# Layer 0 of a two-layer graph network: messages from a per-node table, 125 edges at a time

**Trace summary.** The page is one execution under the profiler, slowest core; times in us unless marked ns, Lnnn a source line. Parts: engine busy times, 40 slices in busy tenths (PEclk is TensorE's granted clock), DMA queues, the critical chain, the costliest instruction groups (busy, mean ns, idle before and its releaser), DMA issues. The chain is left out here.

```text
span 2065.4 us, 45175 instructions
## 1 busy us (share of the span) xinstructions
PE 1874.1 (91%) x12850; PEld 1397.8 (68%) x12851; DVE 1688.8 (82%) x1936; ACT 1296.9 (63%) x1885; POOL 768.8 (37%) x517
## 2 busy tenths in 40 slices
PE   0899999999998999999999995999999999999774
PEld 0455555555555999999999994666666666666674
DVE  4799999999998999999999984777777777677695
ACT  1444444444445999999999982666666666666662
POOL 0334444433331000000000004888888888888100
PEclk9999999999998999999999996999999999999655
DMA  5333333333331000000000003444444443444000
GB/s 157 112 108 112 112 112 110 112 112 107 111 109 31 1 0 0 0 0 0 0 0 0 0 0 73 95 93 94 95 95 95 94 94 91 95 95 95 3 0 9
DMA packets 116964, 135.34 MB, mean 66 GB/s; under 512 B 43663, under 2 KB 101527, under 8 KB 116934
## 3 DMA queue, kind: packets, MB, share of 16 engines
q1 hardware_dynamic: 96400, 123.40, 21.7%
q0 software_dynamic: 19200, 10.07, 3.5%
q10 hardware_dynamic: 1334, 1.51, 0.2%
HBM read 115.82 MB, written 18.63 MB: 65 GB/s over the span
## 5 line engine op out<-in xcount | busy, mean ns | idle before, releaser
L883 PE MATMUL src_sums_ps<-src_place,src_masked 125*128 125x400 f32 x3200 | 582.6, 344 | 5.7 <-DVE src_place L844 5.7
L883 PEld LDWEIGHTS src_sums_ps<-src_place,src_masked 125*128 125x128 f32 x3200 | 582.2, 189 | 6.5 <-DVE src_masked L837 6.4
L1150 DVE TENSOR_SCALAR pick_m<-index_m,node_id 128x1000 fp32r<-128x1000 int16 x550 | 424.9, 824 | 186.5 <-PE gather_ps_m L1283 174.5
L1129 POOL DMA_INDIRECT node_rows_m<-hidden_table,src_id_m x400 | 527.0, 1317 | 121.8 <-issue 116.3
L501 DVE TENSOR_TENSOR outer_m<-bond_ps_m,x_sb_m 128x1000 f32<-128x1000 f32 x400 | 470.3, 1197 | 55.6 <-PE turned_ps_m L600 46.2
L1283 PE MATMUL gather_ps_m<-pick_m,pair_parts 128*128 128x500 f32 x1300 | 392.2, 418 | 9.6 <-DVE pick_m L1150 9.6
L687 POOL TENSOR_TENSOR bond_m<-bond_whole_m,bond_m 64x1000 fp32r<-64x1000 f32 x100 | 233.2, 2332 | 350.1 <-ACT bond_m L548 350.1
L805 ACT ACTIVATE src_place<-node_iota,src_quarter_col 125x800 fp32r<-125x800 int16 x300 | 287.8, 960 | 54.3 <-PE src_sums_ps L883 54.1
L844 DVE TENSOR_SCALAR src_place<-node_iota,src_quarter_col 125x800 fp32r<-125x800 int16 x500 | 298.9, 631 | 10.6 <-PE src_sums_ps L883 3.3
L1283 PEld LDWEIGHTS gather_ps_m<-pick_m,pair_parts 128*128 128x128 f32 x1300 | 225.5, 192 | 97.1 <-issue 42.0
L644 PE MATMUL bond_ps_m<-bond_m,spread_bond_sb 128*128 128x500 f32 x800 | 274.4, 425 | 2.6 <-POOL bond_m L687 2.4
(11 more groups left out here) (136 smaller groups left out, 1714.9 us busy)
## 6 DMA issues: line engine op xcount, KB each, us to landing
index_m<-row_table SPq DMA_DIRECT2D x150, 250.0 KB, 3.3
gathered_m<-window_table SPq DMA_DIRECT2D x200, 64.0 KB, 1.8
bond_whole_m<-bond_rows SPq DMA_DIRECT2D x200, 62.5 KB, 2.4
bond_parts_dram<-bond_m SPq DMA_DIRECT2D x100, 125.0 KB, 3.0
bond_m<-bond_parts_dram SPq DMA_DIRECT2D x100, 125.0 KB
bond_m<-bond_parts_dram SPq DMA_DIRECT2D x200, 62.5 KB
mask_m<-half_table SPq DMA_DIRECT2D x100, 125.0 KB, 2.8
node_rows_m<-hidden_table,src_id_m POOLq DMA_INDIRECT x400
```

The costliest lines, as they stand in the source:

```text
L883: last = nc.tensor.matmul(sums_ps[:, a, b, 0:HALF_QUARTER], masked[:, slot, t, 2 * a:2 * a + 2, :].rearrange("p q c -> p (q c)"), place[:, ...
L1129: pool.indirect_dma_start(node_rows[:, slot, t, :], None, hidden_table, bass.IndirectOffsetOnAxis(src_id[:, at:at + 1], 0)).then_inc(rows_ ...
L1150: nc.vector.tensor_scalar(pick[:, pick_slot(h), :], index[:, slot, :], node_id[:, h:h + 1], None, ALU.is_equal).then_inc(pick_ready, 1)
```

**Timings so far.**

| what | value |
|---|---|
| time, median of 3 runs | 2068.19 us (2066.51 to 2069.87) |
| profiled execution | 2067.22 us, span 2065.4 us |
| PE busy | 1874.1 us (91%) |
| DVE busy | 1688.8 us (82%) |
| ACT busy | 1296.9 us (63%) |
| POOL busy | 768.8 us (37%) |
| DMA | 135.34 MB, 66 GB/s over the span |

**Reference program.**

```python
# x (3125, 32); src, dst (100000,), sorted by dst; edge_attr_16 (100000, 16)
# layer 0: per edge a 32x32 matrix from its 16 bond features, applied to its dst node's row
edge_mats = (bond_features @ kernel + bias).reshape(e, d, d)
neighbors = atom_features[pair_indices[:, 1]]              # pair = (src, dst)
transformed = einsum('eij,ej->ei', edge_mats, neighbors)
s0 = segment_sum(transformed, pair_indices[:, 0], num_segments=n_atoms)
x = layernorm(x + s0)
# layer 1: per edge relu([x[src], ex] @ W1.T + b1), mean over dst, relu(z @ W2.T + b2)
x = layernorm(x + layer1(x))
```

**Change tried.** Preparation: instead of the window table it computes, for every node n, 17 rows of 32: the node's row multiplied by each of the 16 kernel slices, and by the bias (25 x 2 matmuls, ScalarE copies, five stores; 7.0 MB in DRAM). It also finds the lowest dst of each piece of 125 edges, and splits the bond rows of the first eight turns on tiles of 128 partitions.
Message stage: a piece of 125 edges shares 256 table rows (two chunks of 128 partitions, so up to 15 nodes), loaded as 256 bytes a partition. TensorE spreads the bond features and a row of ones over the table rows of a chunk, one DVE operation a chunk compares the node and multiplies, and TensorE multiplies the table rows by the product, summing both chunks. Eight table loads a turn are issued by SyncE and ScalarE, four each, four turns deep. The remaining bond rows are split every fourth turn, eight segments of 500 columns on 128 partitions, and read back by the stage. The old far path stays as the other branch; the old near path goes.

```diff
+PIECE = EDGE_TILE
+PIECES = SUPER // PIECE
+CLOSE_CHUNKS = 2
+CLOSE_ROWS = CLOSE_CHUNKS * 128
+EARLY_SUPERS = 8
+BOND_SEGMENTS = 8
...
-    window_table = nc.dram_tensor("window_table", (TABLE_TILES * NODE_TILE, SPLIT * 128), F32, kind="Internal").ap()
+    edge_table = nc.dram_tensor("edge_table", (NODES * ROW, D), F32, kind="Internal").ap()
...
+                    for part in range(2):
+                        here = slice(part * ROW * D // 2, (part + 1) * ROW * D // 2)
+                        last = nc.tensor.matmul(edge_ps[:, h % EDGE_PS, part, 0:ROW * D // 2], x_cols_sb[rows, h * NODE_TILE:(h + 1) * NODE_TILE],
+                                                node_kernel_sb[rows, here], start=True, stop=True)
+                    last.then_inc(edge_made, 1)
...
+                    nc.scalar.activation(edge_rows[:, h, :].rearrange("p (a r) -> p a r", a=2), edge_ps[:, h % EDGE_PS, :, 0:ROW * D // 2],
+                                         ACT.Copy).then_inc(edge_copied, 1)
+                    if (h + 1) % STORE_TILES == 0:
+                        tiles = slice(h + 1 - STORE_TILES, h + 1)
+                        act.wait_ge(edge_copied, h + 1)
+                        act.dma_start(edge_table.rearrange("(h p r) d -> p h (r d)", p=NODE_TILE, r=ROW)[:, tiles, :], edge_rows[:, tiles, :]).then_inc(edge_stored, 16)
...
+        def load_rows(engine, s, slot, pieces):
+            first_rows = [engine.value_load(piece_first[0:1, bass.ds(s * PIECES + w, 1)], min_val=0, max_val=(N - 1) * ROW) for w in pieces]
+            for w, row in zip(pieces, first_rows):
+                engine.dma_start(table_rows[:, slot, w, :, :], edge_table[bass.ds(row, CLOSE_ROWS), :].rearrange("(p c) d -> p c d", c=CLOSE_CHUNKS)
+                                 ).then_inc(table_loaded[slot], 16)
+        def sync_close(sp):
+            def body(s, slot):
...
+                if not early(s, EARLY_SUPERS) and slot == 0:
+                    sp.wait_ge(chunk_stored, s * (32 // CHUNK_SUPERS) - 32 * (EARLY_SUPERS // CHUNK_SUPERS - 1))
+                if not early(s, TABLE_SLOTS):
+                    sp.wait_ge(spread_done, s * CLOSE_CHUNKS - (TABLE_SLOTS - 1) * CLOSE_CHUNKS)
+                for k, at in enumerate((start, second)):
+                    sp.dma_start(bonds[k * HALF_ROWS:k * HALF_ROWS + SPLIT * BOND, slot, :].bitcast(F32), bond_parts_dram[:, bass.ds(at, GROUP)]
+                                 ).then_inc(bond_loaded[slot], 16)
+                if not early(s, TABLE_SLOTS):
+                    sp.wait_ge(product_done, s * CLOSE_CHUNKS - (TABLE_SLOTS - 1) * CLOSE_CHUNKS)
+                sp.dma_start(near[:, slot, :], row_table[ROWS_DST_NEAR:ROWS_DST_NEAR + 1, bass.ds(start, SUPER)].partition_broadcast(128)).then_inc(index_loaded[slot], 16)
+                if not early(s, TABLE_SLOTS):
+                    sp.wait_ge(turned_done, s * CLOSE_CHUNKS - (TABLE_SLOTS - 1) * CLOSE_CHUNKS)
+                load_rows(sp, s, slot, SYNC_PIECES)
+        def vector_close(dve):
...
+                for c in range(CLOSE_CHUNKS):
+                    dve.wait_ge(spread_done, s * CLOSE_CHUNKS + c + 1)
+                    nc.vector.scalar_tensor_tensor(out=by_group(product[:, slot % 2, c, :]), in0=by_group(near[:, slot, :]), scalar=close_node[:, c:c + 1],
+                                                   in1=spread_ps[:, SUPER_GROUPS * c:SUPER_GROUPS * (c + 1), 0:GROUP],
+                                                   op0=ALU.is_equal, op1=ALU.mult).then_inc(product_done, 1)
+        def scalar_close(act):
...
+            def body(s, slot):
+                if not early(s, 2):
+                    copy_sent(s - 2, slot)
+                if not early(s, 1):
+                    copy_turned(s - 1, slot - 1)
+                if not (isinstance(s, int) and (s < 1 or s - 1 + TABLE_SLOTS >= SUPERS)):
+                    load_rows(act, s - 1 + TABLE_SLOTS, (slot - 1) % TABLE_SLOTS, SCALAR_PIECES)
+                if not (isinstance(s, int) and s >= BOND_CHUNKS * CHUNK_SUPERS):
+                    split_bonds(s, slot)
+        def tensor_close(pe):
+            def spread(s, slot, c):
+                for k in range(SUPER_GROUPS):
+                    rows = slice(k * HALF_ROWS, k * HALF_ROWS + BOND_ROWS)
+                    last = nc.tensor.matmul(spread_ps[:, SUPER_GROUPS * c + k, 0:GROUP], spread_close_sb[rows, c, :], bonds[rows, slot, :],
+                                            start=True, stop=True)
+                last.then_inc(spread_done, 1)
+            def turn(s, slot, c):
+                to = turn_bank(slot)[:, 0:SUPER_GROUPS * EDGE_TILE]
+                for j in range(2):
+                    for w in range(GROUP_TILES):
+                        q = w * 2 + j
+                        last = nc.tensor.matmul(to[w * D:(w + 1) * D, j * PIECE:(j + 1) * PIECE], table_rows[:, slot, q, c, :],
+                                                product[:, slot % 2, c, q * PIECE:(q + 1) * PIECE],
+                                                start=c == 0 and j == 0, stop=c == CLOSE_CHUNKS - 1, skip_group_check=True)
+                last.then_inc(turned_done, 1)
...
+            def body(s, slot):
+                pe.wait_ge(bond_loaded[slot], rounds(s, slot) * 16 * SUPER_GROUPS)
+                for c in range(CLOSE_CHUNKS):
+                    if not early(s, 1):
+                        pe.wait_ge(product_done, s * CLOSE_CHUNKS - CLOSE_CHUNKS + c + 1)
+                    spread(s, slot, c)
+                    if c == 1 and not early(s, 2):
+                        send(s - 2, slot)
+                    if not early(s, 1):
+                        before = (slot - 1) % TABLE_SLOTS
+                        if c == 0:
+                            pe.wait_ge(table_loaded[before], rounds(s - 1, before) * 16 * PIECES)
+                        turn(s - 1, before, c)
...
-                    nc.scalar.activation(pick[:, pick_slot(h), :], index[:, slot, :], ACT.Abs, bias=less_id[:, h:h + 1]).then_inc(distance_ready, 1)
+                    nc.scalar.activation(pick[:, pick_slot(h), :], index[:, slot, :], ACT.Abs, bias=node_id[:, h:h + 1], scale=-1.0).then_inc(distance_ready, 1)
```

More of the change, by code:

```diff
@@ L125, in gnn_program @@
     dst_near_col = sb(top, "dst_near_col", [EDGE_TILE, TILES], F32)
-    first = sb(top, "first", [1, 2, GROUPS], I32)
+    first = sb(top, "first", [1, GROUPS], I32)
+    piece_first = sb(top, "piece_first", [1, E // PIECE], I32)
+    is_close = sb(top, "is_close", [1, 1], I32)
     is_near = sb(top, "is_near", [1, 1], I32)
@@ L212, in gnn_program @@
         consts += [(w_edge_f[at:at + BOND, :], w1_edge) for at in BONDS_AT]
+        consts += [(spread_close_f[at:at + BOND, :, :], spread_close[0:BOND]) for at in range(0, 128, BOND) if at % 64 < SPLIT * BOND]
+        consts += [(spread_close_f[at:at + 1, :, :], spread_close[BOND:ROW]) for at in (SPLIT * BOND, 64 + SPLIT * BOND)]
         consts += [(spread_bond_f[at:at + BOND, :, :], spread_bond) for at in BONDS_AT[:SPLIT]]
@@ L218, in _ @@
                 sp.dma_start(rows_i[:, 0, :], by_prep(dst_rows)).then_inc(rows_loaded, 16)
+                sp.wait_ge(cols_cleared, 1)
+                for g in range(EDGE_PS):
+                    sp.dma_start(x_cols_sb[g * D:(g + 1) * D, 0:N], x_cols).then_inc(kernel_loaded, 16)
+                    sp.dma_start(node_kernel_sb[g * D:(g + 1) * D, :], node_kernel).then_inc(kernel_loaded, 16)
+                sp.dma_start(early_whole[:, :], by_segment(bond_rows[:, 0:EARLY])).then_inc(early_loaded, 16)
                 sp.dma_start(rows_i[:, 1, :], by_prep(src_rows)).then_inc(rows_loaded, 16)
                 sp.dma_start(starts[:, :], span_starts.partition_broadcast(PREP)).then_inc(rows_loaded, 16)
+                sp.dma_start(col_i[:, 0, :], src_cols).then_inc(cols_loaded, 16)
+                sp.dma_start(col_i[:, 1, :], dst_cols).then_inc(cols_loaded, 16)
+                sp.wait_ge(tiles_known, 1)
+                for to, of in ((low_dram, low), (first_dram, first_i), (spread_dram, spread), (piece_first_dram, piece_first_i), (piece_spread_dram, piece_spread)):
+                    sp.dma_start(to.rearrange("o (q c) -> (o q) c", q=PREP), of[:, :]).then_inc(prep_stored, 16)
+                sp.wait_ge(prep_stored, 80)
+                sp.dma_start(low_wide[:, :], low_dram.partition_broadcast(EDGE_TILE)).then_inc(near_loaded, 16)
+                for to, of in ((first, first_dram), (spread_row, spread_dram), (piece_first, piece_first_dram), (piece_spread_row, piece_spread_dram)):
+                    sp.dma_start(to[:, :], of).then_inc(near_loaded, 16)
                 sp.wait_ge(cleared, 1)
@@ L232, in _ @@
-                for to, of in consts[len(consts) // 2:]:
-                    sp.dma_start(to, of).then_inc(consts_loaded, 16)
-                sp.wait_ge(wide_stored, 16)
+                sp.wait_ge(early_split, 2)
```

(188 more changed lines are left out.)

296 lines of the change are left out of this document (225 added, 71 removed).

**Estimate beforehand.** The prediction expected feeding (loads and their issue) to set the message stage's turn at 3.9 us, with DVE no longer the limit: 2068 - 190 (message stage) + 25 (preparation) = 1903 us, range 1830 to 1985.

**After the run.** Slower: a run takes 7.5% more time than it did.

The kernel takes 2223.89 us (median of 4 runs, 2221.28 to 2226.56) against 2068.57 us before: the ratio is 1.0752, 95% interval 1.0733 to 1.0771. The forecast was 1903 us.

The account below looks back on a forecast made before the run.

Parts of the forecast that it names:

- DVE stops being the limit: Layer 0's message stage: DVE work falls from 5.52 us a turn to two operations of 1.20 us, 2.4 us.
- the sum for the feeding: Message stage: loads of about 840 KB a turn, SyncE's seven transfers and ScalarE's four set the turn, estimated at 3.9 us.
- The 0.45 us an issue: Message stage: price of each SyncE transfer issue; seven a turn make 3.2 us.
- The DMA engines as the limit, 3.0 to 4.0 us: Message stage: moving a turn's bytes over 16 engines at 8.7 to 17.2 GB/s takes 3.0 to 4.0 us if all stay busy.
- The strongest way to a slower kernel: Message stage: 1,024 table-row pieces of 256 bytes queue up, a turn over 5.9 us, ending near 2100 us; slower 0.06.
- Two queues share the work: Message stage: SyncE issues seven transfers a turn, 3.2 us, after reading four registers; ScalarE issues four and evacuates.
- TensorE 2.9 us: Message stage, a turn: spreads about 1.4 us, 16 shorter turning matmuls about 1.1 us, with the transposes about 2.9 us.
- 3.9 us a turn: Message stage: estimated turn, against 5.81 us before; 100 turns save about 190 us.
- Preparation 25 us longer: Preparation: the new 7.0 MB table takes 46 us to land, against 22.2 us, and delays the message stage by about 25 us.

**Why the prediction was wrong.**

The main cause: the message stage became bound by SyncE's instruction stream. In each turn SyncE reads four registers (2.57 us) and issues seven transfers (3.67 us), one after the other, with the steps between them 6.53 us in all, and every fourth turn one or two of the reads last up to 1.9 us; the turn in which the loop goes round takes 0.7 us more. The average turn went from 5.81 to 7.14 us, the stage from 588 to 719 us. With the reads of SyncE and ScalarE replaced by addresses from the loop's counter, all transfers kept, the kernel took 1965.25 us instead of 2223.89 us, 259 us less and 5% below the kernel before.

- **DVE stops being the limit: right.** Two operations of 1.25 us a turn stand where there were 5.52 us; DVE idles 65% of the stage.
- **The step that failed: the sum for the feeding.** That the feeding sets the turn was right. But the prediction priced SyncE's seven transfers at 3.2 us and said that SyncE "first reads four registers", with no time for that. The transfers took 3.67 us, the reads 2.57 us. Both prices were in the trace of the kernel before, whose SyncE read two registers a turn and had slack for it; its row for that line (ns, min/median/max; with the register steps around it two reads start 0.66 us apart):

```profile
L436 SPq TENSOR_LOAD <-first x200: 262/267/278, 49.5 to 623.5; - x100
```

  The 0.45 us an issue is half of a row of two issues that lasts 0.90 us; that row ends with the second issue and leaves out the steps behind it. The two start 0.55 us apart. An estimate from these two distances, 7 x 0.55 + 4 x 0.66, gives 6.5 us, near the 6.53 us that SyncE then took, and more than the 5.81 us of the turn before.

- **The DMA engines as the limit, 3.0 to 4.0 us: wrong here.** They were 48% busy in the stage. With half of each table transfer the kernel took 2283.15 us, 59 us more, as the issue went from 333 to 478 ns. The strongest way to a slower kernel was put down to 256-byte pieces that queue up; a slower kernel came, but not so.
- **Two queues share the work: not a relief.** ScalarE has the same four reads and four transfers between its copies. Without the reads of SyncE alone the kernel took 2144.20 us, as ScalarE's reads then came last; without ScalarE's alone 2196.76 us.
- **TensorE 2.9 us: wrong, and hidden.** It needs 4.14 us a turn, seen where the reads were gone. The prediction halved the turning matmuls' time with their columns; eight of them took 1.05 us at 250 columns (the line below is from the kernel before) and take 1.06 us at 125. The two transposes took 0.72 us, where the prediction left 0.4 us for them.

```profile
300.47 1.05 PE L600 MATMUL turned_ps_m<-outer_m,kernel_sb 128*32 128x250 f32 x16
```

- **3.9 us a turn was out of reach even with free reads.** Without the reads of both engines the stage took 459 us, not the 398 us of the forecast (588 - 190). SyncE still never waited: seven issues with their steps are 4.1 us a turn (6.4 us less 2.2 us of waits, where its reads alone were gone), and beside the stores of the bond split they grew, to about 4.5 us on average. TensorE's 4.14 us would have stopped the turn there next.
- **Preparation 25 us longer: nearly right.** It grew by 30 us.
- **A cost that was not foreseen:** while the big stores of the bond split are under way, register reads take longer. With stores of an eighth of the size the stage was 42 us shorter (one run), and SyncE's reads over 400 ns went from 41 to 1. Why a read slows down stays open.

The Trainium skill, page "DMA: Bandwidth & Descriptors", section "Latency and other measured facts", puts the floor of a `tensor_load`, the register read, at about 600 ns; the trace agrees if the steps around it are counted (0.63 to 0.66 us), while its instruction alone, at 267 ns, lies below it. The same page, section "Issuing engines are not separate DMA queues", calls the issue time "usually small relative to the DMA itself". In this kernel it was not: 0.52 us an issue with its steps (3.67 us for seven), one after the other on one engine, against 1.8 us to landing with many transfers under way at once.

**What to carry to other kernels.**

Write down the instruction stream of each engine that issues transfers as one more sum per turn, with a price for every issue, address step and register read, before asking how many bytes the turn moves. A wait "for a DMA" whose transfers land quickly, with DMA engines half idle and an issuing engine that never waits, pointed here to the issuing engine as the limit. Deeper buffers would not shorten such a stream; that was not tried here. In this kernel a register read for each transfer cost more than the transfer's issue (0.63 to 0.66 us against 0.52 us, steps included).

**What the runs showed of the hardware that was not expected.**

- An issue of 32 KB over 128 partitions occupies SyncE for 333 ns, one of 16 KB over 64 partitions for 478 ns.
- A register read of 267 ns grew to as much as 1901 ns on SyncE while the split's stores were being issued and moved; with stores of an eighth of the size the longest was 421 ns. Issues grow too: with the reads of both engines gone, SyncE's table issues of 333 ns lasted up to 1918 ns.
- Eight matmuls into four column groups took as long at 125 columns (1.06 us) as at 250 (1.05 us), at a granted clock of 1.00 (2.4 GHz).
